# Gated memory: the memory state's decay scaling moves from GpSimd to ScalarE

### What does this kernel compute?

```python
def _L0_attn_ref(x, Wq, bq, Wk, bk, Wv, bv, Wg, bg, input_bias, norm_scale):
    q = x @ Wq + bq
    k = (x @ Wk + bk) * inv_sqrt_d
    v = x @ Wv + bv
    i_pre, f_pre, o_pre = jnp.split(x @ Wg + bg, 3, axis=-1)
    log_i = softcap(i_pre + input_bias)          # 10 * tanh(x / 10)
    log_f = -jax.nn.softplus(f_pre)
    def step(carry, inp):
        M, n, m = carry
        qt, kt, vt, li, lf, op = inp
        m_next = jnp.maximum(lf + m, li)
        i_s = jnp.exp(li - m_next)
        f_s = jnp.exp(lf + m - m_next)
        M = f_s[:, :, None] * M + i_s[:, :, None] * (vt[:, :, None] * kt[:, None, :])
        n = f_s * n + i_s * kt
        h_raw = jnp.einsum('bij,bj->bi', M, qt)
        denom = jnp.maximum(jnp.abs(jnp.einsum('bi,bi->b', n, qt))[:, None], 1e-06)
        h = jax.nn.sigmoid(op) * (h_raw / denom)
        return ((M, n, m_next), h)
    ...
    return out / rms * norm_scale
```

### What was edited?

The multiplication of the state by the first decay leaves GpSimd's list, where it was one `tensor_tensor` of 128x512 with the decay broadcast along the 64 columns of each pair. It becomes eight ScalarE activations of 128x64, one for each pair, with the pair's column of `g` as the scale for each partition. They stand between `square_h` and `queries`. The semaphores that the step waits for are the same, and so is who waits for it.

```diff
-                def scale_memory(c):
-                    pool.wait_ge(g_done, c + 1)
-                    after(pool, memd_done, c)
-                    after(pool, mem_done, c)
-                    after(pool, mt_done, c)
-                    TT(mems[:], mem[:], bc(g[c % 2][:, 0].unsqueeze(2), [128, P8, D]), ALU.mult).then_inc(mems_done, 1)
...
                     at(age_memory, t - 2)
-                    at(scale_memory, t - 1)
                     at(scatter, t - 5, range(5, B))
...
+                def scale_memory(c):
+                    act.wait_ge(g_done, c + 1)
+                    after(act, memd_done, c)
+                    after(act, mem_done, c)
+                    after(act, mt_done, c)
+                    for p in range(P8):
+                        last = A(mems[:, p], mem[:, p], ACT.Identity, scale=g[c % 2][:, 0, p:p + 1])
+                    last.then_inc(mems_done, 1)
...
                     at(square_h, t - 2)
+                    at(scale_memory, t - 1)
                     at(queries, t)
```

### Where does the old version spend its time?

How to read it: one execution, slowest core, us unless ns; L and a number is a source line. 1 busy time by engine, 2 the same in 40 slices (tenths; PEclk the granted TensorE clock), 3 DMA queues, 4 the chain that set the end, 5 groups by cost and what they waited for, 6 DMA issues and landing times. The chain is left out here.

```text
span 3800.5 us, 72376 instructions
## 1 busy us (share of the span) xinstructions
PE 3130.6 (82%) x26624; PEld 1820.9 (48%) x26624; DVE 2525.0 (66%) x3580; ACT 2135.6 (56%) x3116; POOL 2199.0 (58%) x1391
## 2 busy tenths in 40 slices
PE   7999999698988888439993766676778999999997
PEld 5777777455555555314441222222224555555555
DVE  7888888588888888418761333333377777777771
ACT  5667667487777777204442555555644555444551
POOL 7777777226888888620005454555166667666660
PEclk9999999899999999659996787778899999999996
DMA  1111111111111111134441232332211122121211
GB/s 40 41 41 40 36 41 41 47 32 51 51 53 50 55 55 50 38 135 150 151 151 58 90 93 87 99 101 90 96 41 45 48 56 62 53 63 48 56 51 41
DMA packets 243482, 249.31 MB, mean 66 GB/s; under 512 B 80278, under 2 KB 168191, under 8 KB 242687
## 3 DMA queue, kind: packets, MB, share of 16 engines
q1 hardware_dynamic: 209040, 200.70, 17.4%
q0 software_dynamic: 25600, 26.01, 2.7%
q10 hardware_dynamic: 8496, 17.97, 1.3%
HBM read 128.60 MB, written 115.96 MB: 64 GB/s over the span
## 5 line engine op out<-in xcount | busy, mean ns | idle before, releaser
L1749 POOL DMA_INDIRECT D_row<-yb,P_gi x400 | 382.8, 957 | 659.3 <-DMA D_prob<-keepp 367.5
L618 POOL DMA_INDIRECT xb<-B_yt,P_gi x400 | 520.6, 1302 | 120.9 <-issue 114.0
L2360 POOL TENSOR_TENSOR E_w<-E_w,E_rs 128x1024 f32<-128x1024 f32 x200 | 380.6, 1903 | 309.0 <-DVE E_rs L2283 309.0
L189 POOL TENSOR_TENSOR A_kmask<-A_ksb,A_pack_a 128x3584 f32<-128x3584 f32 x56 | 356.5, 6366 | 152.3 <-ACT A_ksb L336 152.3
L2354 POOL TENSOR_TENSOR E_hs<-E_w 128x512 f32<-128x512 f32 x200 | 255.3, 1277 | 77.3 <-ACT E_w L2242 77.3
L2242 ACT ACTIVATE E_w<-E_w 128x1024 f32<-128x1024 f32 x200 | 211.4, 1057 | 132.2 <-DVE E_w L2275 129.6
L2267 DVE TENSOR_REDUCE E_mx<-E_lg 128x16 f32<-128x1024 f32 x188 | 223.1, 1187 | 70.1 <-PE E_lg L2091 69.5
L1917 DVE TENSOR_TENSOR D_h<-D_x,D_hid 128x512 f32<-128x512 f32 (+1 forms) x56 | 35.6, 636 | 340.1 <-ACT D_hid L1856 257.3
L418 DVE COPY A_vbd<-A_v 128x512 f32<-128x512 f32 x392 | 248.7, 680 | 15.0 <-PE A_v L276 14.9
L2091 PE MATMUL E_lg<-S_wxs,E_ya 64*128 64x512 f32 x752 | 224.0, 670 | 16.0 <-DMA E_ya<-y 8.5
L2238 ACT ACTIVATE E_ob<-E_o 128x128 f32<-128x128 f32 (+1 forms) x187 | 51.9, 278 | 329.3 <-PE E_o L2133 307.7
(11 more groups left out here) (330 smaller groups left out, 7504.5 us busy)
## 6 DMA issues: line engine op xcount, KB each, us to landing
R_xs<-xb SPq DMA_DIRECT2D x64, 256.0 KB, 2.6
yb<-R_ys SPq DMA_DIRECT2D x64, 256.0 KB, 2.0
B_x<-h SPq DMA_DIRECT2D x25, 512.0 KB, 4.1
h<-B_hh SPq DMA_DIRECT2D x25, 512.0 KB
A_xg<-in_xw SPq DMA_DIRECT2D x56, 224.0 KB, 3.0
h<-A_res ACTq DMA_DIRECT2D x56, 224.0 KB, 2.0
R_pack_w<-in_pack_x SPq DMA_DIRECT2D x64, 193.5 KB, 2.7
D_hx<-h SPq DMA_DIRECT2D x48, 256.0 KB
```

What stands on the lines that cost most here:

```text
L189: nc.gpsimd.tensor_tensor(kmask[i % 2][:], bc(ksb[i % 2][:].unsqueeze(2), [128, J, H, Q]), bc(head_of_row[:].unsqueeze(1).unsqueeze(3), [1 ...
L618: pool.indirect_dma_start(out=xb, out_offset=bass.IndirectOffsetOnAxis(ap=routed.gi[0:k, c, b:b + 1], axis=0), in_=yt[c % LT][0:k, D * row ...
L1749: pool.indirect_dma_start(out=row[n % LR][:, k, b], out_offset=None, in_=yb, in_offset=bass.IndirectOffsetOnAxis(ap=idx[:, c, i:i + 1], ax ...
L2360: TT(w3, w3, bc(rs[g % 3][:].unsqueeze(2), [128, 2 * SH, G]), ALU.mult).then_inc(w_done, 1)
```

### What were the times without the change?

| what | value |
|---|---|
| time, median of 3 runs | 3800.92 us (3780.35 to 3801.94) |
| profiled execution, its own time | 3802.27 us |
| its span | 3800.5 us |
| PE / DVE / ACT / POOL busy, whole span | 82% / 66% / 56% / 58% |
| stretch 900 to 1540 us (640 us): PE / DVE / ACT / POOL busy | 568.39 / 548.58 / 486.48 / 528.14 us |
| scaling on POOL, 25 times | 1.045 us median (1.043 to 3.081) |

### What did the forecast say?

No engine was taken as full: a chain through VectorE's and TensorE's lists and back sets a chunk's 32.4 us. A loss of 0.7 us in each of 25 chunks, about 18 us, gave 3819 us, range 3790 to 3856.

### Faster or slower?

Run time went up by 2.6%.

The kernel takes 3883.76 us (median of 10 runs, 3870.91 to 3897.32) against 3781.1 us before (median of 10 runs, 3760.88 to 3801.94): a ratio of 1.0264, 95% interval 1.0237 to 1.0291. The change makes it 2.6% slower.

The account below looks back on a forecast made before the run.

Parts of the forecast that it names:

- The scaling on GpSimd lies off the chain: Gated memory: taking the 1.04 us operation from GpSimd in each of 25 chunks gains nothing by itself.
- its 0.8 us back: VectorE scan beside the GpSimd scaling: took 1.26 us against 0.42 us, so about 0.8 us returns in every second chunk.
- Eight activations are about 1.4 us, perhaps 2: ScalarE's list: eight added small activations, estimated from two taking 0.34 us; a scale for each partition may make it 2.
- The turn moves by 1.4 to 1.9 us, which costs 0.7 us a chunk: TensorE turns the scaled state later; after slack and scan gain, 0.8 us in one chunk kind, 0.6 us in the other.
- The 1.1 us that VectorE's output product had to spare: VectorE's output product, behind attend: this slack absorbs part of the 1.9 us delay, so it starts about 0.8 us later.
- Should the granted clock fall ahead of the turn, the matmuls behind cost more: TensorE idles longer ahead of turning the state; its clock may fall there and slow later matmuls; no size given.
- The other side, that VectorE's residual no longer runs beside work of a freed GpSimd, near 3785 us: VectorE's residual and scans: up to 1.5 us saved every second chunk, ScalarE cost hidden at 0.11 us an activation.

### Why was the prediction wrong?

The prediction was 3819 us, 0.5% slower than the 3800.92 us known then, with a range from 3790 to 3856 us; 3883.76 us lies outside. The direction and the place were right, the size was not.

**The main cause.** TensorE waits for the scaled state in each of the 25 chunks (47.6 us in all), and in 18 of the 20 chunks from 874 us on its granted clock falls from 1.00 (2.4 GHz) to 0.50 (1.2 GHz) for some microseconds in or behind its waits. The scaling took eight activations of ScalarE, 2.0 us together, between the layernorm's square and the queries, and TensorE's list could not go on to the matmuls behind the turn. With the same eight activations one step earlier in ScalarE's list, ahead of that square, the kernel took 3763.2 us, a ratio of 0.9968 (0.9945 to 0.9991) to the kernel before: TensorE's matmuls waited 5.6 us for the state in the whole stage where they had waited 47.6 us, the clock in the stretch from 900 to 1540 us was 0.98 where it had been 0.94 (0.97 before), and the loss was gone. With most of TensorE's two waits, ahead of the turn and ahead of the matmuls that centre the chunk's output (`center_out`), filled by repeated projections, so that the state came as late as ever but the clock stood at 1.00 in the whole stretch, the ratio was 1.0046 (1.0025 to 1.0067). So of the 2.64% about 0.5%, net, is left with the turn late and the clock up, and about 2.2% goes once TensorE is kept busy and its clock with it.

Point by point:

- *The scaling on GpSimd lies off the chain.* This held. Without it GpSimd waited longer for the weights, 125.7 us in the stretch from 900 to 1540 us against 18.2 us before, and nothing was gained by that in the changed kernel. The VectorE scan that had stood beside the scaling in every second chunk did get its 0.8 us back: its mean in that stretch fell from 838 to 417 ns. It is 415 ns with the scaling one place earlier too, and 0.42 us in each of 25 chunks, some 10 us, is near the 0.3% by which that kernel was faster than the one before; that this is the reason is not shown.
- *Eight activations are about 1.4 us, perhaps 2.* Mis-sized in the sum, which took the 1.4 us: they took 2.00 to 2.01 us. Two activations of 128x64 that copy from PSUM, with no scale read from a tile, took 0.34 us together; with a scale for each partition one takes 336 ns, and they follow each other at about 0.24 us (2.01 less 0.336, over 7). The Trainium skill, page "ScalarE: Activation LUTs", section "What ACT_TABLE_LOAD costs", gives 186 ns and 0.833 ns an element for an activation, 93 ns more for each [128,1] operand read from a tile, and an overlap of 93 ns between neighbours; that makes 332 ns for one and about 2.0 us for eight, an estimate by that page, and the trace agrees.
- *The turn moves by 1.4 to 1.9 us, which costs 0.7 us a chunk.* Near in the mean, and partly by luck. From VectorE's step `arg`, about where a chunk starts, to the turn it was 15.97 us and 18.28 us in two neighbouring chunks before, and 18.36 us in two chunks after, one with the clock up and one without: 2.4 us later than in the one kind, 0.1 us later than in the other. At full clock a chunk took 33.4 us. That is 1.7 us more than the 31.7 us of the one kind, where the sum had 0.8 us, and 0.3 us more than the 33.1 us of the other, where it had 0.6 us; over the mean of 32.4 us it is 1.0 us. The 1.1 us that VectorE's output product had to spare were there: with the scaling on GpSimd and a projection computed three times, the turn came some 1.5 us later in a chunk that kept its clock, and the chunk took 32.0 us instead of 31.7 us. With the clock held up the changed kernel measured 0.46% slower.
- *Should the granted clock fall ahead of the turn, the matmuls behind cost more.* This is the step that failed. It was named, and neither priced nor put into the sum, and the range ended below it; what it stood for came to about 2.2%, some 82 us, against the 18 us of the whole sum. A sign was there before the change: from 900 us on the clock by chunk was 1.00 and 0.95 in turn, with chunks of 31.7 and 33.1 us, and in the chunk from 1195 us the matmuls of `center_out`, behind a wait of 3.29 us, took 1.98 us instead of 1.09 us. (The 1.4 us between the chunks are not the clock's price alone, as VectorE's residual, its addition of the output to the input, took 2.85 us instead of 1.28 us in the longer ones.) After, a wait of 1.3 to 2.2 us for the state comes just behind that one, and from 874 us on only two chunks keep a clock of 1.00, at 33.4 us; the others stand at 0.87 to 0.96 and take 35.4 to 38.3 us. Kept busy in the second wait alone, the changed kernel took 3819.36 us (ratio 1.013) at a clock of 0.99. The Trainium skill, page "TensorE: Matmul & The Clock Gate", section "What's actually happening", says that the array is gated to half its clock when it has not been busy, and that activity releases it; the trace agrees, with stretches at 0.50 behind waits and at 1.00 in steady work.
- *The other side, that VectorE's residual no longer runs beside work of a freed GpSimd, near 3785 us.* It put an activation at 0.11 us, where the sum had 0.17 us and the trace after 0.25 us (2.01 over 8). The meeting became rarer: the residual's mean was 1649 ns over 17 chunks after, against 2067 ns over 20 before, where an undisturbed one takes 1280 ns. It was not what moved the time. The kernel with the scaling moved one step up met it more often, 2144 ns in the mean, and was the fastest of all.

That the longer work of ScalarE is the loss, the simplest rival, was ruled out by adding eight such activations, at the same place and unread, to the kernel before: 3786.53 us, a ratio of 1.0023 (0.9999 to 1.0047).

**What stays open.** In most chunks with a fallen clock VectorE's output product starts about 3 us after the last `attend` matmul ends by the records (1229.11 and 1232.06), where it was 0.11 us in a chunk before and 0.76 us in an undisturbed one after. The ends of matmuls are modelled in the records; the trace's semaphore events tell that TensorE was late, not VectorE. In the chunk from 1201 us the two halves of `attend` signalled at 1227.48 and 1232.02, 4.54 us apart, where it was 2.70 us in the undisturbed chunk from 1131 us, 2.62 us in a chunk with the waits filled, and 1.85 and 2.05 us in two chunks before. So some 1.8 us of the 4.8 us that the first takes longer than the second arise in a stretch where the granted clock reads 1.00, and no run shows why. The 2.2% is thus the measured difference between TensorE kept busy and not; that matmuls at half clock make up all of it is not shown. The control, three projections in the kernel before, lost its clock for itself and took 3826.74 us (1.0139), so it shows only that repeated projections are no gain of their own.

### What carries over to other kernels?

Before an operation goes to another engine, look at who waits for its result and where in the new engine's list it will stand. Eight spare activations on ScalarE cost 0.2% here; the same work one place earlier or later in its list made a difference of nearly 3% (0.9968 against 1.0264). Price a new wait on TensorE twice, once as delay at full clock and once with the matmuls behind it at half clock, and take the second as too low rather than too high (it leaves out some 1.8 us of 4.8 us in the chunk from 1201 us), above all where the trace before shows the clock dipping in some chunks already. ScalarE stood idle for 0.95 and 4.00 us just ahead of the layernorm's square in the two chunks read before, and the scalings, put there, cost nothing.

### What was not expected of the hardware?

The clock fell behind short waits: in the changed kernel's chunk from 1201 us TensorE waited 2.20 and 2.18 us with about 2 us of matmuls between, and then stood at 0.50 for some three microseconds from 1220. In the chunk from 1131 us waits of 1.54 and 2.18 us went by with the clock at 1.00. And more work made the kernel faster: twice more of one projection and once more of another, whose results are thrown away, took it from a ratio of 1.0264 to 1.0046.
